# Splitting the residual of the messages from pairs into quads on VectorE and ScalarE, in a graph-layer kernel

### What does this kernel compute?

```
msg = concatenate([x[col], edge_attr], axis=1)          # 206250 edges, 64 + 64 features
h = relu(msg @ W1a.T + b1a) @ W1b.T + b1b               # 128 hidden, 64 out
sums = segment_sum(h, row, num_segments=6250)
agg = sums / maximum(counts, 1)[:, None]
z = relu(concatenate([x, agg]) @ W2a.T + b2a) @ W2b.T + b2b
y = layernorm(x + concatenate([z, x]) @ Wr.T + br)
```

### Which lines change?

`rest`, `middle_part` and `low` work on one quad (four tiles, 256 columns) in place of a pair (eight tiles, 512 columns), so that each is issued twice for a pair. Their semaphores `s_r`, `s_mid` and `s_l` count quads. `permute` of an even quad waits for the `low` of that quad alone. On VectorE both `rest` come first, the first `low` is put between the two halves of `places`, the second behind them, and `classes` always stands behind the second `low` and ahead of `onehot`; before, it stood ahead of `rest` or, in turns with other extra work (`busy`), at the turn's end.

```diff
@@ message / permute (TensorE)
                             if q >= 2 and q % 2 == 0:
-                                e.wait_ge(s_r, q // 2)
+                                e.wait_ge(s_r, q)
...
                         if h == 0:
-                            e.wait_ge(s_l, q // 2 + 1)
+                            e.wait_ge(s_l, q + 1)
...
@@ middle_part (ScalarE)
-                    def middle_part(m):
-                        n = 4 * of_pair(m)
-                        e.wait_ge(s_r, m + 1)
-                        e.activation(Z[:, m % 2, 0:n, 1, 0:D], Zr[:, 0:n, :], ACT.Copy).then_inc(s_mid, 1)
+                    def middle_part(q):
+                        j = 4 * (q % 2)
+                        e.wait_ge(s_r, q + 1)
+                        e.activation(Z[:, q // 2 % 2, j:j + 4, 1, 0:D], Zr[:, j:j + 4, :], ACT.Copy).then_inc(s_mid, 1)
...
                         if m - 1 in front:
-                            middle_part(front[m - 1])
+                            for q in range(2 * front[m - 1], 2 * front[m - 1] + of_pair(front[m - 1])):
+                                middle_part(q)
@@ rest, low (VectorE)
-                    def rest(m):
-                        n = 4 * of_pair(m)
-                        e.wait_ge(s_x, m + 1)
-                        if m >= 1:
-                            e.wait_ge(s_mid, m)
-                        e.tensor_tensor(Zr[:, 0:n, :], MS[:, 0:n * D].rearrange("p (j f) -> p j f", f=D),
-                                        Z[:, m % 2, 0:n, 0, 0:D], ALU.subtract).then_inc(s_r, 1)
-
-                    def low(m):
-                        n = 4 * of_pair(m)
-                        e.wait_ge(s_mid, m + 1)
-                        e.tensor_tensor(Z[:, m % 2, 0:n, 2, 0:D], Zr[:, 0:n, :],
-                                        Z[:, m % 2, 0:n, 1, 0:D], ALU.subtract).then_inc(s_l, 1)
+                    def rest(q):
+                        j = 4 * (q % 2)
+                        e.wait_ge(s_x, q // 2 + 1)
+                        if q >= 2:
+                            e.wait_ge(s_l, q - 1)
+                        e.tensor_tensor(Zr[:, j:j + 4, :], MS[:, j * D:j * D + 4 * D].rearrange("p (j f) -> p j f", f=D),
+                                        Z[:, q // 2 % 2, j:j + 4, 0, 0:D], ALU.subtract).then_inc(s_r, 1)
+
+                    def low(q):
+                        j = 4 * (q % 2)
+                        e.wait_ge(s_mid, q + 1)
+                        e.tensor_tensor(Z[:, q // 2 % 2, j:j + 4, 2, 0:D], Zr[:, j:j + 4, :],
+                                        Z[:, q // 2 % 2, j:j + 4, 1, 0:D], ALU.subtract).then_inc(s_l, 1)
@@ order on VectorE
                         ranks(2 * m - 1)
-                        if 0 <= m + LEAD // 2 < NP and not busy(2 * m - 1):
-                            classes(m + LEAD // 2)
-                        if m - 1 in front:
-                            rest(front[m - 1])
+                        f = front.get(m - 1)
+                        if f is not None:
+                            for q in range(2 * f, 2 * f + of_pair(f)):
+                                rest(q)
                         if 0 <= 2 * m - 2 < NQ:
                             places(2 * m - 2, 0)
+                        if f is not None:
+                            low(2 * f)
+                        if 0 <= 2 * m - 2 < NQ:
                             places(2 * m - 2, 1)
-                        if m - 1 in front:
-                            low(front[m - 1])
+                        if f is not None and of_pair(f) == 2:
+                            low(2 * f + 1)
+                        if 0 <= m + LEAD // 2 < NP:
+                            classes(m + LEAD // 2)
                         if m + 1 in front:
                             onehot(front[m + 1])
...
-                        if 0 <= m + LEAD // 2 < NP and busy(2 * m - 1):
-                            classes(m + LEAD // 2)
```

More of the change, by code:

```diff
@@ L797, in _ @@
                     e.wait_ge(s_relu, NQ)
-                    e.wait_ge(s_r, NP)
+                    e.wait_ge(s_r, NQ)
                     for c in range(NC):
@@ L1201, in _ @@
                     e.wait_ge(p_sc, 32)
-                    def busy(i):
-                        return (0 <= i + 4 < NQ and ((i + 4) % 4 == 3 or i + 4 == NQ - 1)) or any(
-                            block_at(i, lag) is not None for lag in (11, 10, 7))
                     index(0)
```

### What does the profiler show before the change?

The page is one execution under the profiler, slowest core; times in us unless marked ns, Lnnn a source line. Parts: engine busy times, 40 slices in busy tenths (PEclk is TensorE's granted clock), DMA queues, the critical chain, the costliest instruction groups (busy, mean ns, idle before and its releaser), DMA issues.

```text
span 1578.1 us, 41866 instructions
## 1 busy us (share of the span) xinstructions
PE 1527.1 (97%) x13337; PEld 1244.1 (79%) x13337; DVE 1370.0 (87%) x3954; ACT 1021.3 (65%) x2010; POOL 1005.5 (64%) x929
## 2 busy tenths in 40 slices
PE   9899999999999999999999999999999999996997
PEld 6677777777787777778778778888888888875886
DVE  5789989989889898988988999999899989885886
ACT  2577777777777777777777775655555555682222
POOL 2366666666666666666667767777667676766551
PEclk9999999999999999999999999999999999998998
DMA  6555655555565565556556659899989999767997
GB/s 201 163 165 161 173 155 170 160 169 169 157 170 165 162 174 158 166 159 172 167 157 170 177 165 310 269 288 298 280 277 298 279 280 290 223 191 275 358 366 216
DMA packets 135501, 335.40 MB, mean 213 GB/s; under 512 B 36506, under 2 KB 69565, under 8 KB 129016
## 3 DMA queue, kind: packets, MB, share of 16 engines
q0 software_dynamic: 53184, 224.62, 44.7%
q1 hardware_dynamic: 81028, 104.02, 25.0%
q10 hardware_dynamic: 1076, 4.09, 1.0%
HBM read 213.07 MB, written 119.52 MB: 211 GB/s over the span
## 4 chain that ended last, share of the span: by engine, by line
PE 78%; DVE 12%; DMA 3%; issue 3%; POOL 1%; ACT 1%; SPq 0%; DVEq 0%; POOLq 0%; ACTq 0%
PE HH L553 18%; PE MS L562 18%; PE PA L578 12%; PE PBk L578 11%; PE RK L591 8%; DVE M L1037 4%; DMA gbuf<-region,idx 2%; PE PA L591 2%; PE RK L671 2%; PE CK L638 2%; PE RK L676 2%; DVE Z L1028 1%; DVE OH L1158 1%; DVE Zr L1022 1%; DVE pos L1042 1%
## 5 line engine op out<-in xcount | busy, mean ns | idle before, releaser
L1325 POOL DMA_INDIRECT region<-stg,dest x806 | 875.9, 1087 | 467.6 <-ACT stg L872 285.8
L562 PE MATMUL MS<-W,hT 128*128 128x64 f32 x3224 | 514.8, 261 | 4.2 <-DVE pos L1042 2.4
L562 PEld LDWEIGHTS MS<-W,hT 128*128 128x128 f32 x3224 | 468.6, 192 | 5.6 <-DVE pos L1042 2.8
L553 PE MATMUL HH<-eab,pw 128*128 128x512 f32 x806 | 434.4, 621 | 1.6 <-ACT hT L821 1.6
L1037 DVE TENSOR_SCALAR M<-pos_of,pos 128x384 bf16<-128x384 int16 x1612 | 422.3, 323 | 0.5
L578 PE MATMUL PA<-Z,M 128*128 128x195 bf16 x2418 | 340.3, 249 | 15.2 <-DVE Z L1028 10.4
L578 PE MATMUL PBk<-Z,M 128*128 128x195 bf16 x2418 | 339.7, 249 | 0.0
L578 PEld LDWEIGHTS PA<-Z,M 128*128 128x128 bf16 x2418 | 222.9, 107 | 143.6 <-issue 118.2
L872 ACT ACTIVATE stg<-PA 120x585 bf16<-120x585 f32 x403 | 263.6, 654 | 107.6 <-PE PA L578 107.0
L821 ACT ACTIVATE hT<-HH 128x512 f32<-128x512 f32 x403 | 242.3, 601 | 83.3 <-PE HH L553 83.2
L872 ACT ACTIVATE stg<-PBk 120x585 bf16<-120x585 f32 x403 | 265.7, 659 | 46.2 <-PE PBk L578 45.9
(11 more groups left out here) (213 smaller groups left out, 1510.1 us busy)
## 6 DMA issues: line engine op xcount, KB each, us to landing
eab<-in_ea SPq DMA_DIRECT2D x201, 256.0 KB
kb<-keyd SPq DMA_DIRECT2D x201, 128.0 KB
pw<-ptab SPq DMA_DIRECT2D x403, 32.0 KB
region<-stg,dest POOLq DMA_INDIRECT x806
gbuf<-in_xt ACTq DMA_DIRECT2D x6, 422.5 KB
ptab<-OH SPq DMA_DIRECT2D x7, 256.0 KB, 2.2
gbuf<-region,idx POOLq DMA_INDIRECT x98, 8.6
eab<-in_xt SPq DMA_DIRECT2D x12, 130.0 KB
```

Of the source, the lines that this page charges most:

```text
L553: e.matmul(HH[:, :], pw[:, q % 4, :], eab[:, c % NB, at_q:at_q + GE], start=True, stop=True).then_inc(s_h, 1)
L562: ins = e.matmul(MS[:, o:o + D], hT[:, q % 2, 128 * j:128 * j + 128], W[:, W_1B:W_1B + D], start=True, stop=True)
L1325: e.indirect_dma_start(region[s], bass.IndirectOffsetOnAxis(ap=dest[:, g:g + 1], axis=0), stw[:, g % NS, :], None).then_inc(s_sc[g % NS], 16)
```

### How fast was the old version?

| what | value |
|---|---|
| time, median of 3 runs | 1576.77 us (1576.01 to 1581.51) |
| time of the profiled execution | 1579.8 us |
| its span, first to last instruction | 1578.1 us |
| TensorE clock, mean granted | 0.99 of full speed |
| TensorE busy | 1527.1 us, 97% of the span |
| VectorE busy | 1370.0 us, 87% |
| ScalarE busy | 1021.3 us, 65% |
| GpSimd busy | 1005.5 us, 64% |

### Did it help?

The edit saved 0.51% of the run time.

The changed kernel takes 1569.66 us, the median of seven runs (1564.02 to 1572.57), against 1576.77 us for seven runs of the kernel before. The ratio is 0.9949, with a 95% interval of 0.9936 to 0.9963: 7 us or half a per cent faster, at the edge of what was forecast as measurable. The profiled execution took 1570.0 us in place of 1579.8.

A forecast was written before the change was run, and what follows sets the result against it. TensorE, busy 97% of the span, bounds the kernel. Terms -6.3 - 3 + 0.5 = -8.8 us, taken as -8.3, bring the profiled 1579.8 to 1571.5; 3 us lower for the median gives 1568.5 us, range 1558 to 1586.

The forecast's parts named there:

- late turns: 21 turns where VectorE is behind by a block's work: 0.15 us won in each, -3 us.
- plain turns: Some 105 turns without a block's extra work: each loses its 0.06 us wait ahead of `PA`, -6.3 us.
- stretched `M`: In some turns longer `M` on VectorE eat more than the spare 0.06 us: sum taken as -8.3, not -8.8.
- class sums: Turns with class sums, where added VectorE work may run over behind an `index`: +0.5 us for all.
- hidden wait: TensorE's unlisted wait for `low` ahead of `PA` in a plain turn: 0.06 us, 6.3 us over some 105 turns.
- The cost that decided: How long a half `low` holds VectorE: between 0.34 and 0.45 us, the lower taken.
- The first rival: Halves on VectorE don't overlap, each `low` holds it 0.45 us: +13 us, 1590 us; chance 0.13.
- I take 0.15 for each: Gain assumed for each of the 21 turns delayed by a block's work on VectorE, together -3 us.
- A wait of ScalarE's `evict` ahead of `PA`: Sign that would prove the forecast wrong: TensorE held at `PA` by ScalarE, whose `evict` was forecast to end at 451.20, wanted at 451.44.
- The second rival: Nothing won, the wait changes its place: plain turns keep 6.05 to 6.09 us, 1573 to 1579 us; chance 0.25.
- The third: Rival: all waits go, those of late turns too: -19.6 us, 1557 us; chance 0.12.
- Slower `M`: Sign that would prove the forecast wrong: GpSimd slowing `M` on VectorE where it now stands; no size given.

The follow-up runs named there:

- e9: The changed kernel run again without edit, beside the split with `classes` at its old places on one chip: 1568.64 us, 0.9949 of the kernel before.
- e1: The changed kernel with `classes` back at its old places (ahead of `rest`, or at the turn's end), split kept: 1562.55 us, 0.9916 of the kernel before.
- e3: The changed kernel with `classes` moved to the end of every turn, split kept: 1565.41 us, 0.9935 of the kernel before.
- e4: The changed kernel with `evict` of `PA` between ScalarE's half copies and `copy_chain` behind them all: 1573.28 us, 0.9971 of the kernel before.
- e5: The changed kernel with a second, unused `classes` of the same size ahead of the first, from turn 4 on: 1605.27 us, 1.0189 of the kernel before.
- e2: The kernel before with only the new order: whole pairs, `classes` between `low` and `onehot`: 1575.48 us, 1.0003 of the kernel before.

### Why was the prediction right, and where it was not?

The time lies 1.2 us above the forecast, well inside the range. That it is so close is in part luck: the late turns were forecast 2.6 us too good, and against that stand 0.5 too little for the plain turns, 0.5 taken off the sum for stretched `M`, of which there were few, and a charge for the class sums that may have been too high. The terms came out like this.

- **Plain turns: right, a little under-sized.** Forecast were 0.06 us a turn, 6.3 in all; measured are 6.8 over 98 turns, 0.07 each. The steps stand: first `low` 2.08 us into the turn (forecast 2.10), half `rest` 415 ns on average (forecast 0.42 us) that hold the engine for 0.34 each, `evict` 2.90 us into the turn (forecast 2.90), 0.45 spent ahead of the second `positions` (forecast 0.50), 0.10 left over (forecast 0.06). The turn of the earlier trace rows and the one shown above differ by 0.08: of the hidden wait 0.06 shows ahead of `PA`, and the spans behind it, from `PA` to the `message` and on to the next turn, were 0.01 shorter each. What the prediction did not see is that the wait was no fixed 0.06 but hung on slow `M`: it took one turn for all.
- **The cost that decided: right.** A half `low` holds VectorE for 0.33 to 0.34 us, the lower bound. The first rival, halves that do not overlap, is refuted by the starts of `M` and `classes`. The Trainium skill, page "VectorE: DVE Perf Modes", section "Two Vector instructions with no wait between them", let this be expected: an instruction is held where its input or output starts in another group of partitions than the last one's. Here `onehot` (446.44) and `positions` behind it (447.23) start 0.03 and 0.04 us after the end of what precedes them, while `M` and `classes` start before the end of a `low`. The sentence of its section "The DRAIN you can't avoid", by which the next one doesn't start until the pipe is empty, does not describe these rows; the same paragraph adds that one that is not held starts earlier, which the prediction left out when it set the section against the other.
- **Late turns: wrong.** The step that failed is "*I take 0.15 for each*", 3 us for 21 late turns: the 42 late turns won 0.4 together (0.5 in e9). The working set one price, 0.43 for the halves and `classes`, against one reserve, the 0.62 to spare of the earlier trace rows. The four turns with both `chain_counts` and `chain_places` have no such reserve: there the `message` waits for `chain_places`, which follows the second `positions` on VectorE (in one of them it ended at 409.10 and the `message` started at 409.21; with the change both come 0.45 later in the turn, 404.35 and 404.45). They lost 1.8 us, and no term stood for it. Turns behind an `index` were said to lose "about as much" as others win beyond 0.19; four of them lost 1.2 and five won 0.8. How much of the price is the moved `classes` e1 and e3 show: without it the late turns take 5.3 to 5.9 us less. For the turn of the earlier trace rows the size came out, 0.18 won and 0.19 forecast, by two errors that cancel: the `message` came 0.26 earlier behind L687 (2.52 us in place of 2.78), and 0.08 went behind it, as the cost of the wait.
- **A wait I had named as a sign of error.** "*A wait of ScalarE's `evict` ahead of `PA`*" is there, in late turns only. In the plain turn the cover was priced rightly, 0.24 us; it is gone where `rest` is late. e4 showed that the wait can be removed, and that the next one comes up at once.
- **Turns with class sums: open.** Forecast +0.5, measured +1.2 in one profile and +0.1 in the other (1362.94 - 945.28 = 417.66 against 417.52). 0.95 of the 1.2 lies in turn 145 alone, which took 8.59 us before, 9.54 and 8.85 with the change. A single profile does not tell this term.
- **The second rival, the wait changing its place,** is refuted in plain turns (6.00 us; it asked for 6.05 or more) and true in late ones, where waits on `evict` and `positions` stand in place of those on `low`. **The third,** all waits gone, needed 1557 us; e1 comes closest with 1562.55, by leaving `classes` where it was.
- **Slower `M`,** the last sign of error, did not show: in the groups by line, 140 to 950 us, an `M` takes 316 ns on average with the change and 325 before, and 9 take over 400 ns in place of 94.

### What carries over to other kernels?

When the engine that bounds a kernel waits for the tail of a chain over two other engines, halving the links of the chain can remove the wait although it costs those engines time; check first that the next thing they deliver in the turn has room for the added instructions, and how much. Work that nobody waits for soon, here `classes`, belongs behind the last thing in the turn that somebody does wait for, and its price is to be sought in the turns with extra work, not in the plain turn, where it looks free. A change made of a split and a move should be timed in its parts: here one part won and the other gave almost half of that back.

### What did the runs show of the hardware that was not expected?

A wait of TensorE ahead of the `message` costs more than its length. After the wait at 463.79 in e5 the second pair of `message` matmuls starts 0.35 us after the first (464.14), while in a turn without it the distance is 0.28. The rows of TensorE's weight loads, of the change in a plain turn and then of e5, show a difference:

```profile
447.68 0.30 PEld L562 LDWEIGHTS MS<-W,hT 128*128 128x128 f32 x2
```

```profile
463.78 0.30 PEld L563 LDWEIGHTS MS<-W,hT 128*128 128x128 f32 x2 [0.28 <-DVE pos L1051]
```

Undisturbed, the weights are loaded 0.08 us ahead of their matmul (447.76); after the wait, the load and the matmul start together (463.78, 463.79). e4 has the one without the other. In a plain turn of it the load is late and the matmul isn't (it starts 1.80 us behind `PA`, as undisturbed):

```profile
338.44 0.30 PEld L562 LDWEIGHTS MS<-W,hT 128*128 128x128 f32 x2
...
338.47 0.40 PE L562 MATMUL MS<-W,hT 128*128 128x64 f32 x2
...
338.79 0.36 PE L562 MATMUL MS<-W,hT 128*128 128x64 f32 x2
```

The lead is 0.03 us and the next pair 0.32 behind. Over all turns of e4, lead and distance add up to 0.36: a lead of 0.08 goes with 0.28, 0.07 with 0.29, 0.05 with 0.31, 0.04 with 0.32, none with 0.36. So what a wait here costs beside its length is the lead of the load, 0.08 us at most, and a release that comes too late for the load alone already costs part of it. A wait ahead of `PA` costs less: in e2 it is 0.15 (0.18 less the usual 0.03), and the turn (449.85 to 456.01) is 0.16 longer. For a forecast: add up to 0.08 us to each wait ahead of a `message` that appears, and to each that goes.
